# Dividing the attention probabilities by their row sums on ScalarE instead of VectorE

## What was changed

`normalise` moves from VectorE's program (a `tensor_scalar` multiply in place) to ScalarE's (an activation Copy with a scale for each row, in place). In the middle groups ScalarE scales tiles 0 and 1 behind the two exponentials and one weight split, tile 2 behind the fourth exponential, and tile 3 behind the next group's `k_turn`. In the last group the scalings come directly behind each pair of exponentials, and two weight splits move behind them. VectorE keeps the reciprocals and the transposes.

```diff
 (ScalarE)
+            def normalise(g, u):
+                at = (g % 2) * UT + u
+                act_e.wait_ge(rcp_done, score_no(g, u) + 1)
+                nc.scalar.activation(p_cols(g, u), p_cols(g, u), ACT.Copy,
+                                     scale=row_rcp[:, at:at + 1]).then_inc(norm_done, 1)
...
                     weight_hi(("wo", g - 1, 0))
+                normalise(g, 0)
+                normalise(g, 1)
+                if g > 0:
                     weight_hi(("wo", g - 1, 1))
                     o_hi(g - 1)
                 exponent(g, 2)
                 exponent(g, 3)
+                normalise(g, 2)
                 k_turn(g + 1, 0)
+                normalise(g, 3)
                 pt_hi(g, 0)
                 if g > 0:
                     v_hi(*va)
...
             exponent(last, 3)
             exponent(last, 2)
-            weight_hi(("wo", last - 1, 1))
-            weight_hi(("f", 3))
+            normalise(last, 3)
+            normalise(last, 2)
             o_hi(last - 1)
             exponent(last, 1)
             exponent(last, 0)
+            normalise(last, 1)
+            normalise(last, 0)
+            weight_hi(("wo", last - 1, 1))
+            weight_hi(("f", 3))
 (VectorE)
-            def normalise(g, u):
-                at = (g % 2) * UT + u
-                dve.wait_ge(rcp_done, score_no(g, u) + 1)
-                nc.vector.tensor_scalar(p_cols(g, u), p_cols(g, u), row_rcp[:, at:at + 1], None,
-                                        ALU.mult).then_inc(norm_done, 1)
...
                 reciprocal(g, 0)
-                normalise(g, 0)
                 reciprocal(g, 1)
                 turn(g, 0)
-                normalise(g, 1)
                 turn(g, 1)
...
                 maximum(g, 3)
                 reciprocal(g, 2)
-                normalise(g, 2)
                 reciprocal(g, 3)
                 turn(g, 2)
-                normalise(g, 3)
                 k_times_cos(g + 1, 0)
                 k_sum(g + 1, 0)
                 turn(g, 3)
...
             reciprocal(last, 3)
-            normalise(last, 3)
             reciprocal(last, 2)
-            normalise(last, 2)
             o_lo(last - 1)
             maximum(last, 1)
             maximum(last, 0)
             reciprocal(last, 1)
-            normalise(last, 1)
+            reciprocal(last, 0)
             last_pt_lo(last, 3, 0)
-            reciprocal(last, 0)
             last_pt_lo(last, 3, 1)
-            normalise(last, 0)
             last_pt_lo(last, 2, 0)
```

## What the kernel has to compute

```python
scores = jnp.einsum('bhtd,bhsd->bhts', q, k) * (1.0 / np.sqrt(HD))
scores = jnp.where(mask, scores, -jnp.inf)
att = jax.nn.softmax(scores, axis=-1)
out = jnp.einsum('bhts,bhsd->bhtd', att, v)
x = _layernorm(x + out_as_rows @ wo)
x = _layernorm(x + down(silu(gate(rmsnorm(x))) * up(rmsnorm(x))))
```

## The kernel as it stood

| what | value |
|---|---|
| time, median of 3 runs | 296.09 us (296.05 to 297.22) |
| span of the profiled execution (slowest core) | 293.6 us |
| TensorE matmul (PE) busy | 257.7 us (88%) |
| VectorE (DVE) busy | 242.3 us (83%) |
| ScalarE (ACT) busy | 166.7 us (57%) |
| GpSimd (POOL) busy | 170.9 us (58%) |
| chain that ended last: VectorE, DMA, TensorE, ScalarE | 42%, 17%, 12%, 5% of the span |
| of it: `normalise` (line 728), `turn` (line 738) | 14%, 8% |

### Profiler output for the unedited kernel

How to read it: one execution, slowest core, us unless ns; L and a number is a source line. 1 busy time by engine, 2 the same in 40 slices (tenths; PEclk the granted TensorE clock), 3 DMA queues, 4 the chain that set the end, 5 groups by cost and what they waited for, 6 DMA issues and landing times.

```text
span 293.6 us, 4153 instructions; the slowest of 8 cores (288.5 to 293.6 us)
## 1 busy us (share of the span) xinstructions
PE 257.7 (88%) x1407; PEld 222.2 (76%) x1407; DVE 242.3 (83%) x329; ACT 166.7 (57%) x263; POOL 170.9 (58%) x96
## 2 busy tenths in 40 slices
PE   7986598699689979998899999789996869997992
PEld 7775587598478859886788898579895749885881
DVE  2665899969996989799999979999998882578863
ACT  4742725575647465655856675656548674651630
POOL 0231825579648473977395487739595993571500
PEclk9997999799999979999999999999999987999997
DMA  7994233724286229524922763396467667446500
GB/s 193 290 328 155 71 101 79 183 95 102 54 180 214 57 63 278 189 45 112 300 79 66 198 242 80 70 279 218 93 154 282 212 214 221 143 165 211 198 0 36
DMA packets 27668, 45.88 MB, mean 156 GB/s; under 512 B 6656, under 2 KB 17792, under 8 KB 27648
## 3 DMA queue, kind: packets, MB, share of 16 engines
q1 hardware_dynamic: 27648, 45.63, 52.8%
HBM read 36.18 MB, written 0.26 MB: 124 GB/s over the span
## 4 chain that ended last, share of the span: by engine, by line
DVE 42%; issue 17%; DMA 17%; PE 12%; SPq 6%; ACT 5%; POOL 0%; DVEq 0%; ACTq 0%; POOLq 0%
DVE probs L728 14%; DVE probs L738 8%; DMA raw<-wq_items_in 7%; DVE S L716 5%; DMA raw<-wv_items_in 4%; SPq L424 4%; DMA probs<-mask_in 4%; DVE k_cos L754 2%; DMA raw<-xt_items_in 2%; DVE k_cos L748 2%; DVE O_lo L802 2%; PE Y L969 2%; PE Y L971 1%; PE Y L970 1%; ACT probs L528 1%
## 5 line engine op out<-in xcount | busy, mean ns | idle before, releaser
L463 POOL TENSOR_TENSOR wq_lo<-raw,wq_hi 128x1024 fp32r<-128x1024 f32 x17 | 42.6, 2519 | 33.3 <-DMA raw<-wq_items_in 24.1
L728 DVE TENSOR_SCALAR probs<-probs,row_rcp 128x256 f32<-128x256 f32 (+3 forms) x32 | 50.2, 1568 | 0.6
L528 ACT ACTIVATE probs<-S,neg_max 128x256 f32<-128x256 f32 (+3 forms) x32 | 25.2, 789 | 28.3 <-DVE neg_max L716 28.2
L470 POOL TENSOR_TENSOR k_rot<-k_rot,sink 128x512 f32<-128x512 f32 x16 | 20.7, 1296 | 31.8 <-ACT k_rot L540 27.3
L969 PE MATMUL X<-wv_hi,xT_hi 128*128 128x256 f32 x128 | 36.7, 287 | 2.2 <-DVE k_cos L748 1.2
L738 DVE STREAM_TRANSPOSE probs<-probs 128x256 f32<-128x256 f32 (+3 forms) x28 | 37.5, 1339 | 0.2
L970 PE MATMUL X<-wv_lo,xT_hi 128*128 128x256 f32 x128 | 36.2, 283 | 0.0
L971 PE MATMUL X<-wv_hi,xT_lo 128*128 128x256 f32 x128 | 36.2, 283 | 0.0
L463 POOL TENSOR_TENSOR wo_lo<-raw,wo_hi 128x1024 fp32r<-128x1024 f32 x14 | 35.0, 2519 | 0.4 <-ACT wo_hi L518 0.4
L969 PEld LDWEIGHTS X<-wv_hi,xT_hi 128*128 128x128 f32 x128 | 24.5, 191 | 5.0 <-DVE V_lo L763 2.2
L969 PE MATMUL X<-xT_hi,wk_hi 128*128 128x512 f32 x64 | 25.8, 403 | 2.7 <-POOL xT_lo L463 2.0
(11 more groups left out here) (188 smaller groups left out, 737.2 us busy)
## 6 DMA issues: line engine op xcount, KB each, us to landing
raw<-f_items_in SPq DMA_DIRECT2D x17, 512.0 KB, 4.4
raw<-wq_items_in SPq DMA_DIRECT2D x15, 512.0 KB, 5.3
raw<-wo_items_in SPq DMA_DIRECT2D x15, 512.0 KB, 6.1
PT_lo<-probs SPq DMA_DIRECT2D x28, 128.0 KB, 2.6
PT_lo<-probs SPq DMA_DIRECT2D x28, 96.0 KB, 2.4
raw<-wk_items_in SPq DMA_DIRECT2D x8, 256.0 KB, 2.8
raw<-xt_items_in SPq DMA_DIRECT2D x4, 512.0 KB, 8.7
raw<-wv_items_in SPq DMA_DIRECT2D x4, 512.0 KB, 6.1
```

The costliest lines, as they stand in the source:

```text
L463: nc.gpsimd.tensor_tensor(item_place(item, 1), item_view(item), item_place(item, 0).bitcast(F32), ALU.subtract).then_inc(w_lo_pool, 1)
L470: nc.gpsimd.tensor_tensor(k_rot[:, h], k_rot[:, h], sink[:, h * HALF:(h + 1) * HALF], ALU.mult).then_inc(k_sin_done, 1)
L528: nc.scalar.activation(in_halves(p_cols(g, u), u), score_view(S[:, score_no(g, u) % 2], u), ACT.Exp, bias=neg_max[:, at:at + 1], scale=-1. ...
L728: nc.vector.tensor_scalar(p_cols(g, u), p_cols(g, u), row_rcp[:, at:at + 1], None, ALU.mult).then_inc(norm_done, 1)
```

## A guess before measuring

The prediction took VectorE and TensorE as nearly full in the middle groups, with TensorE's idle time bounding the gain. Its sum was 296 - 10 - 3 + 2.5, about 285.5 us, between 280 and 292.

## Measured

The edit saved 3.3% of the run time.

The changed kernel took 287.78 us in the median of 4 runs (285.14 to 293.48), against 296.07 us (295.94 to 297.22) before: a ratio of 0.967 with a 95% interval of 0.959 to 0.975. It is faster by some 3%. In the profiled executions the median span of the eight cores fell more, from 293.05 to 279.25 us; the slowest core, which sets the time, lies 4.0 us above the median one in the changed kernel (283.3 us) and 0.6 us above it before (293.6 us). Once more, beside the experiments on another chip, it had a ratio of 0.960 (0.944 to 0.976).

The account below looks back on a forecast made before the run.

Parts of the forecast that it names:

- the 1.57 us of a scaling: VectorE: 32 scalings of 1.568 us, 50.2 us in all, leave it, about 6.3 us a group.
- 2 us for the first half of a group: Middle groups: the first two tiles pass behind one weight split on ScalarE; VectorE reaches the third maximum about 2 us sooner.
- half a microsecond for the second: Middle groups, second half: tile 3 waits behind the next group's turn of k; little more is won, perhaps half a microsecond.
- this cap: Middle groups: TensorE's idle 1.1 and 1.9 us of the stretches bound the gain, taken as 1.4 us a group.
- the term of 10 us: Seven groups before the last: 1.4 us won in each, about 10 us.
- 3 us go in the last group: Last group: TensorE idles 6.0 of 26.0 us and the chain holds scalings up to 2.55 us; about 3 us should go.
- The term that was to return: Behind the attention: 2.5 us return, as a busy GpSimd still has to split the feed-forward weights.
- ScalarE's price: ScalarE: a group's 2,560 columns of scaling cost about 2.9 us, raising its load to some 20 us a stretch.
- The strongest way to the other side: ScalarE's order delays k's turn and v's high half; TensorE waits about a microsecond more each group, near 302 us; slower 0.09.

## Review

### Why the prediction came out right in the sum, and where its steps missed

The forecast was 285.5 us, in a range of 280 to 292, and 287.78 us was measured. The direction and the size held; of the steps, some did not.

**What made the kernel faster.** The main cause is that VectorE's scalings no longer wait, in the middle of VectorE's fixed order, for GpSimd's instructions to end. With the scalings kept on VectorE, but read from PSUM, they took 27.7 us instead of 50.2, and the kernel took 281.68 us, against 288.04 for the changed kernel and 299.9 for the old one on the same chip; its six middle groups took 153.3 us, the changed kernel's 154.75. And in the old kernel 234 of 256 scalings end a short time behind a GpSimd instruction, 0.15 us for 256 columns to 0.55 us for 1,024, while one of 512 columns beside an idle GpSimd takes 0.44 us and not 1.83. The prediction took the 1.57 us of a scaling as its work. It was right that this time was on the chain, so the removal was priced well; it did not see that 256 columns took as long as 1,024 (1.66 and 1.56 us in the mean), which showed that most of it was no work.

**The middle groups.** The prediction worked out 2 us for the first half of a group and half a microsecond for the second. In one group of each trace, the way from the first reciprocal to the third maximum took 3.7 us (162.73 to 166.41) instead of 5.7 (172.63 to 178.36), and the second half, to the end of tile 3's transpose, 10.1 us instead of 10.5. Both terms held. But the prediction let each of seven groups win 1.4 us only, the time that TensorE had idle in one, and this cap did not hold: 2.6 us came from group 0 and 11.6 from the six others, 1.9 us a group, so the term of 10 us measured 14.2.

**TensorE as the bound.** The step behind that cap, that TensorE's idle time limits what a group can win, failed. With one of the three products of each v projection left out, at a granted clock of 1.00, TensorE was busy some 1.5 us less in a group, and the kernel took 288.20 us against 288.04, with groups shorter by 0.4 us at most. What the chain shows instead is a loop: tile 3's transpose, SyncE's issues, the loads of the next weights, ScalarE's splits, the next exponentials. Its VectorE half fell from 16.8 to 14.4 us in one group, its load half stayed at about 11 us. This would explain why 41.1 us less of busy VectorE gave some 14 us, but the loop was read from the chain, and no experiment tried it: that it is the bound is not shown.

**The last group.** The prediction let 3 us go in the last group. The scalings did end 4.9 us sooner, counted from the first maximum, and the group won 0.3 us, since 4.5 us returned behind the scalings. On ScalarE they stand ahead of the copies of the transposed tiles. Putting one weight split back ahead of them took away TensorE's wait of 4.2 us for that split, and the group still took 26.3 us, with a new wait for the copies and the clock at 0.50 behind it; on the one core where the clock did not fall it took 23.7 us. With the scalings on VectorE, read from PSUM, the same stretch took 20.8 us at a clock of 1.00. That ScalarE's order is what holds the group is drawn from these rows; its scalings in this group alone were not moved back.

**The term that was to return.** The prediction set 2.5 us against the gain, which were to return behind the attention, in the splits of the feed-forward weights. That part is unchanged, 41.70 and 41.74 us. What returned did so in the last group and ahead of it, where 1.0 us more passes before the first maximum. The sum came out near because a gain that was set too low and a gain that did not come stood against each other, and because the median core's gain does not show in full: in the profiled executions the median core won 13.8 us and the slowest one 10.3 us, and the median time fell by 8.3 us. That 285.5 lies so close to 287.78 is in part luck.

**ScalarE's price.** For the scalings on ScalarE the estimate was 2.9 us a group; they measured 3.3: 0.50, 0.71, 0.93 and 1.15 us for the four widths. The Trainium skill, "ScalarE: Activation LUTs", section "What ACT_TABLE_LOAD costs", states about 280 ns plus 0.833 ns a column for an activation with one operand that holds a value for each row; that would be 0.49, 0.71, 0.92 and 1.13 us, an estimate from that page, and the trace agrees within 0.02 us. The strongest way to the other side, TensorE waiting about a microsecond longer in each group for ScalarE, did not happen in the middle groups: TensorE idles 1.3 and 0.0 us in the two stretches of the changed kernel, 1.1 and 1.9 us before.

### What to carry to other kernels

When instructions of one form take much the same time whatever their width, look at what else ends just before they end: the time may be a wait. Here it was had back by letting the instruction read from PSUM, without giving its work to another engine. A work moved to an engine with free time is also a place in that engine's fixed order, so read what stands behind it, as the copies of the last group did here. And a TensorE that is busy for a whole stretch need not be what bounds it; take some of its work away and see if the stretch gets shorter.

### What the runs showed of the hardware

A wait of TensorE cost more than its own length where the clock fell behind it. In the kernel before, after a stretch in which TensorE was busy for 1.04 of 3.80 us, the granted clock was 0.50 for the next 5.8 us; the windows of the last group, on core 6, show it:

```profile
236.40:240.20 3.80, 1.04 (x6) 0.63 (x7) 3.80 (x7) 2.60 (x5) 3.42 (x3) 0.90 0.56 206
240.20:244.00 3.80, 3.78 (x18) 3.80 (x19) 2.46 (x4) 2.27 (x3) 2.60 (x2) 0.50 0.70 210
244.00:246.00 2.00, 2.00 (x8) 2.00 (x7) 0.00 (x0) 0.00 (x0) 1.74 (x1) 0.50 0.87 209
```

What that costs shows where the clock did not fall. In the changed kernel with one weight split put back, the way from the last group's first maximum to the addition of the residual took 23.7 us on the one core whose clock stayed at 1.00, and 25.7 to 26.8 us on the seven whose clock fell to 0.50 in it.

The two chips of the experiments differed. On the first, in two successive groups of core 6, the kernel that scales from PSUM had a granted clock of 0.81 with TensorE busy throughout. The six middle groups of this core took 163.5 us there and 151.6 us on the second chip:

```profile
129.60:157.50 27.90, 27.90 (x144) 25.09 (x143) 22.50 (x37) 16.42 (x27) 16.75 (x11) 0.81 0.46 132
157.50:185.30 27.80, 27.80 (x144) 25.00 (x143) 22.55 (x36) 17.37 (x28) 19.02 (x12) 0.81 0.53 152
```

What lowered the clock on that chip is open; no run here isolates it.
